# Three blocks of a macaron layer become one program per engine, and work moves across the two old block edges

### What does this kernel compute?

```python
def ffn(h, w_gate, w_up, w_down):          # bitlinear: weights -1, 0, 1 times their mean magnitude
    return bitlinear(bitlinear(h, w_gate) * bitlinear(h, w_up), w_down)

def attn(h, ...):                          # gated linear attention, 32 heads, 8 shared k and v heads
    q, k, v = rope(h @ Wq.T), rope(h @ Wk.T), h @ Wv.T
    dt = softplus(h @ Win.T + dt_bias)
    G = cumsum(dt * -exp(A_log_bias))      # per sequence of 256 tokens
    y = (causal(exp(G_i - G_j)) * (q @ k.T)) @ (v * dt)
    gate = h @ Wg.T
    return (rmsnorm(y) * gnorm_w * silu(gate)) @ Wo.T

x = x + 0.5 * ffn(layernorm(x), ...)       # x: 1024 tokens x 512
x = x + attn(layernorm(x), ...)
x = x + 0.5 * ffn(layernorm(x), ...)
```

### Which lines change?

All of it is issued as one block with one function per engine that runs the three stages one after another, with semaphores (`Handover`) for what the edges had ordered. PSUM banks and the small tiles of the norms are shared by the stages. In the first pass the high and low parts of W_k and W_g are made during the V projection; the first pass has an order of its own (`PROLOGUE`); the low parts of W_v are made between the steps of the first FFN's last product; and the first four layer norm tiles of the second FFN are made in the last pass of attention ("-" marks them: B statistics, N reciprocal root, normalize, transpose and high part, D low part).

```diff
-            for k in range(1, KT):                       # first_half, VectorE
+        def split_wv(k):
+            if 1 <= k < KT:
                 dve.wait_ge(split_hi, k + 1)
                 dve.tensor_tensor(wv_lo[:, k, :], wv_raw[:, k, :], wv_hi[:, k, :].bitcast(F32),
                                   ALU.subtract).then_inc(split_lo_dve, 1)
-            ffn.down_vector(dve)
+        ffn.down_vector(dve, split_wv)                   # step(t), then split_wv(t)
...
             ffn.down_pool(pool)                          # first_half, GpSimd
+        early.gpsimd(pool, 0)                            # low part of W_k
+        early.gpsimd(pool, 2)                            # low part of W_g
...
             for n in range(4, 8):                        # first_half, ScalarE
                 v_copy(n)
+            if n == 5:
+                early.scalar(act, 0)                     # high part of W_k
...
             for n in range(9, NV):
                 v_copy(n)
+            if n == 12:
+                act.wait_ge(g_stored, 16)
+                early.scalar(act, 2)                     # high part of W_g
...
+PROLOGUE = {
+    "tensor": steps("R0 R1 G0 G1 R2 R3 R4 R5 R6"),
+    "scalar": steps("W1 R0 R1 K0 E0 R2"),
+    "vector": steps("W1 C0 C1 A0 A1 L0 C2 L1 A2 C3"),
+    "gpsimd": steps("R0 R1 M0 M1"),
+    "sync": steps(""),
+}
...
 ORDER = {                                                # ends of the orders
-    tensor: "... T4 O3 T5 R0+ R1+ Y7 R2+ O4 T6 O5 T7 R3+ O6 O7 G0+ R4+ R5+ R6+ G1+"
+    tensor: "... T4 O3 T5 R0+ R1+ Y7 R2+ O4 T6 O5 T7 N0- N1- R3+ O6 N2- O7 N3- G0+ R4+ R5+ R6+ G1+"
-    scalar: "... Y7 T6 K0+ R2+ T7"
+    scalar: "... Y7 T6 K0+ R2+ T7 N0- N1- N2- N3-"
-    vector: "... C0+ T5 C1+ Y7 T6 X4 A0+ X5 A1+ T7 X6 L0+ C2+ L1+ A2+ C3+ X7"
+    vector: "... C0+ B0- B1- T5 C1+ Y7 B2- T6 N0- N1- X4 A0+ D0- X5 A1+ T7 B3- N2- D1- X6 N3- D2- L0+ C2+ L1+ A2+ C3+ X7 D3-"
-    gpsimd: "... M0+ Y6 W0+ W2+ R0+ R1+ Y7 M1+"
+    gpsimd: "... M0+ Y6 N0- N1- W0+ W2+ R0+ R1+ Y7 N2- N3- M1+"
...
+            if what == "W":                              # attention, ScalarE, high part of W_q
+                if n == 1 and g == 0:
+                    act.wait_ge(handover.v_ready, NV)
...
-            for t in range(HEADSTART):                   # second_ffn: head on each engine
-                norm.transpose(pe, t, t, 0)
...
+        @block.tensor                                    # and so for the other four engines
+        def _(pe):
+            half.tensor(pe)
+            attend.tensor(pe)
+            last.tensor(pe)
```

More of the change, by code:

```diff
@@ L13 @@
+from collections import namedtuple
 from contextlib import ExitStack
@@ L89, with norm_tiles, __init__ @@
 HEADSTART = NT // 2
+def norm_tiles(ctx, nc):
+    shapes = {"bn_parts": [P, NT, 6], "mean_var": [P, NT, 2], "var_eps": [P, NT], "rstd": [P, NT], "eps": [P, 1],
+              "power": [P, 1]}
+    return [ctx.enter_context(nc.sbuf_tensor(n, s, F32)) for n, s in shapes.items()]
+Stage = namedtuple("Stage", "sync gpsimd scalar vector tensor")
+Handover = namedtuple("Handover", "v_ready v_copied dt_step gt_copied g_stored")
+NV = 2 * NT
+DT_STEPS = 11
 class Norm:
-    def __init__(self, ctx, nc, tag, x, ident, hi, lo, scale, xn, banks):
-        sb = lambda n, s, d=F32: ctx.enter_context(nc.sbuf_tensor(f"{n}_{tag}", s, d))
+    def __init__(self, ctx, nc, tag, x, ident, hi, lo, scale, xn, banks, tiles):
         self.x, self.ident, self.hi_t, self.lo_t, self.scale = x, ident, hi, lo, scale
         self.xn, self.banks = xn, banks
[L102 to L107, removed]
+        self.parts, self.mv, self.var, self.rstd, self.eps, self.power = tiles
         sig = lambda n: Signal(ctx, nc, f"{n}_{tag}", 2, credit=True)
-        self.consts = ctx.enter_context(nc.semaphore(f"ln_consts_{tag}"))
         self.stat, self.aggr, self.veps, self.rstd_ready = sig("ln_stat"), sig("ln_aggr"), sig("ln_veps"), sig("ln_rstd")
@@ L182, with __init__ @@
 class FeedForward:
-    def __init__(self, ctx, nc, tag, first, x, out_scale, ident, ones, q, place, banks, after=None):
+    def __init__(self, ctx, nc, tag, first, x, out_scale, ident, ones, q, place, banks, head_banks, tiles, after=None):
         sb = lambda n, s, d=F32: ctx.enter_context(nc.sbuf_tensor(f"{n}_{tag}", s, d))
@@ L200, in __init__ @@
               for n, at in enumerate((XN, XN + 2 * KB, PROD, PROD + 2 * KB))]
-        self.norm = Norm(ctx, nc, tag, x, ident, self.x_hi, self.x_lo, X_SCALE, xn, banks["t"] + banks["u"])
+        self.norm = Norm(ctx, nc, tag, x, ident, self.x_hi, self.x_lo, X_SCALE, xn, head_banks,
+                         tiles)
         self.gate_ready, self.up_ready = sig("gate_ready"), sig("up_ready")
@@ L470, in down_pool, with down_vector @@
             self.after.rsqrt(pool, t)
-    def down_vector(self, dve):
+    def down_vector(self, dve, between=None):
         def step(t, slot):
@@ L483, in step @@
                 self.after.normalize(dve, t, slot, 2)
+            if between:
+                between(t)
         if self.after:
@@ new lines, in all_banks, with first_half, sync, gpsimd @@
+def all_banks(ctx, nc):
+    return {n: [ctx.enter_context(nc.psum_tensor(f"bank_{n}{j}", [P, HALF], F32)) for j in range(2)] for n in "tgud"}
+def first_half(ctx, nc, banks, norm, place, x, x_in, x_hi, x_lo, stats, out_scale, ident, ones, q, weights, ternary, squares_in,
+               w_v_in, w_in_in, dt_bias_in, a_log_in, v_dram, g_dram, first_loads, early, handover, v_stored):
+    sb = lambda n, s, d=F32: ctx.enter_context(nc.sbuf_tensor(n, s, d))
+    sem = lambda n: ctx.enter_context(nc.semaphore(n))
+    after_xn = [place(f"xn{n}_attn", [P, HID], F32, XT_LO + n * 2 * KB)[:, :] for n in range(2)]
+    after = Norm(ctx, nc, "attn", x, ident, x_hi, x_lo, 1.0, after_xn, banks["t"], norm)
+    ffn = FeedForward(ctx, nc, "ffn1", True, x, out_scale, ident, ones, q, place, banks, banks["t"] + banks["u"],
+                      norm, after)
+    small = RAW + 2 * MAT
+    wv_raw = place("wv_raw", [P, KT, KVH * D], F32, SPARE)
+    win_raw = place("win_raw", [P, KT, H], F32, small + 16 * KB)
+    win_hi = place("win_hi", [P, KT, P], F32R, small + 17 * KB)
+    win_lo = place("win_lo", [P, KT, P], F32R, small + 19 * KB)
+    wv_hi = place("wv_hi", [P, KT, KVH * D], F32R, Q)
+    wv_lo = place("wv_lo", [P, KT, KVH * D], F32R, small)
+    v = place("v_tiles", [P, 4, HALF], F32, GATE)
+    pre_t, g_t = place("pre_t", [H, TOK], F32, AHEAD), place("g_t", [H, TOK], F32, AHEAD + 4 * KB)
+    names = "pre mag expo one_plus ln_u back rest recip corr pos a_exp g cum".split()
+    pre, mag, e, u, ln_u, d, rest, ru, corr, pos, a, g, G = (
+        place(n, [P, NT * H], F32, INNER_LO + j * KB) for j, n in enumerate(names))
+    dt_bias = sb("dt_bias", [H, 1])
+    tri = place("tri", [P, P], F32, small + 16 * KB + KB // 2)
+    a_log = place("a_log", [P, NT * H], F32, small + 21 * KB)
+    v_bank, b = banks["g"], banks["u"] + banks["d"]
+    x_loaded = [sem(f"x_loaded{s}") for s in range(2)]
+    const_loaded, ones_ready, ln_consts = sem("const_loaded"), sem("ones_ready"), sem("ln_consts")
+    w_loaded = [[sem(f"w{m}_loaded{c}") for c in range(KT)] for m in range(2)] + [[sem("w2_loaded")]]
+    q_stored = [sem(f"q{m}_stored") for m in range(3)]
+    loaded = {n: sem(f"{n}_loaded") for n in ("tri", "wv", "win", "bias", "alog")}
+    cleared, split_hi, split_lo, split_lo_dve = map(sem, ("win_cleared", "split_hi", "split_lo", "split_lo_dve"))
+    pre_ready, pre_copied, nat_ready, act_step = map(sem, ("pre_ready", "pre_copied", "nat_ready", "dt_act_step"))
+    cum_ready, cum_copied, gt_ready = map(sem, ("cum_ready", "cum_copied", "gt_ready"))
+    v_ready, v_copied, step, gt_copied, g_stored = handover
+    dt_out = stats[:, 0:NT, :].rearrange("p t h -> p (t h)")
+    def sync(sp):
+        half = NT // 2
+        sp.dma_start(x[:, 0:half, :], x_in[:, 0:half, :]).then_inc(x_loaded[0], 16)
+        sp.dma_start(ident[:, :], squares_in[:, 0, :]).then_inc(const_loaded, 16)
+        for m in range(2):
+            for c in range(KT):
+                part = slice(c * FP, (c + 1) * FP)
+                sp.dma_start(ffn.raw[m][:, part], weights[m][:, part]).then_inc(w_loaded[m][c], 16)
+        sp.dma_start(x[:, half:NT, :], x_in[:, half:NT, :]).then_inc(x_loaded[1], 16)
+        sp.dma_start(ffn.raw[2][:, :], weights[2]).then_inc(w_loaded[2][0], 16)
+        sp.dma_start(wv_raw[:, :, :], w_v_in).then_inc(loaded["wv"], 16)
+        sp.dma_start(dt_bias[:, :], dt_bias_in).then_inc(loaded["bias"], 16)
+        for m in range(3):
+            sp.wait_ge(ffn.q_done[m].sem, ffn.q_done[m].now(0, FT))
+            sp.dma_start(ternary[m], ffn.flat(ffn.q[m])).then_inc(q_stored[m], 16)
+        sp.dma_start(win_raw[:, :, :], w_in_in).then_inc(loaded["win"], 16)
+        sp.dma_start(tri[:, :], squares_in[:, 1, :]).then_inc(loaded["tri"], 16)
+        sp.dma_start(a_log[:, :], a_log_in.partition_broadcast(P)).then_inc(loaded["alog"], 16)
```

(327 more changed lines are left out.)

902 lines of the change are left out of this document (339 added, 563 removed), and 2 rows, old and new, of the table ORDER.

### Where does the old version spend its time?

How to read it: one execution, slowest core, us unless ns; L and a number is a source line. 1 busy time by engine, 2 the same in 40 slices (tenths; PEclk the granted TensorE clock), 3 DMA queues, 4 the chain that set the end, 5 groups by cost and what they waited for, 6 DMA issues and landing times. The chain is left out here.

```text
span 1089.5 us, 16258 instructions
## 1 busy us (share of the span) xinstructions
PE 1051.6 (97%) x5234; PEld 797.7 (73%) x5234; DVE 648.1 (59%) x1331; ACT 554.3 (51%) x1465; POOL 444.3 (41%) x404
## 2 busy tenths in 40 slices
PE   4999899699999999999999999999999999989998
PEld 3444478488888888888888888888888888854443
DVE  6965632178657746855875775687477568553211
ACT  5444013277646746655664674566467457413310
POOL 1434200364626354462635545354373544224320
PEclk9999999899999999999999999999999999989999
DMA  9221043512213131230222113022221205000001
GB/s 377 97 106 63 1 145 85 156 44 77 86 53 78 40 106 41 58 125 2 78 44 102 65 33 126 1 78 54 92 78 26 73 3 196 1 1 0 1 19 58
DMA packets 36647, 78.17 MB, mean 72 GB/s; under 512 B 2112, under 2 KB 27200, under 8 KB 32480
## 3 DMA queue, kind: packets, MB, share of 16 engines
q1 hardware_dynamic: 36576, 77.28, 22.1%
HBM read 66.52 MB, written 10.75 MB: 71 GB/s over the span
## 5 line engine op out<-in xcount | busy, mean ns | idle before, releaser
L1024 POOL TENSOR_TENSOR rot_sin<-rot_sin,rotary_and_mask 128x512 f32<-128x512 f32 x80 | 103.6, 1297 | 150.0 <-ACT rot_sin L1064 150.0
L1139 DVE SCALAR_TENSOR_TENSOR prob<-s,stats,prob 128x128 f32<-128x128 f32 x384 | 105.6, 341 | 51.4 <-PE s L1177 43.6
L1154 DVE SCALAR_TENSOR_TENSOR z<-y,rinv,z 128x128 f32<-128x128 f32 x256 | 72.0, 344 | 60.3 <-POOL rinv L1041 59.4
L1177 PE MATMUL j<-wo_hi,z_t_hi 128*128 128x512 f32 x256 | 102.9, 402 | 0.0
L1177 PE MATMUL j<-wg_hi,ax_hi 128*128 128x512 f32 x256 | 102.8, 401 | 0.0
L1177 PE MATMUL r<-ax_hi,wq_hi 128*128 128x512 f32 x256 | 100.9, 394 | 0.0
L1177 PE MATMUL j<-wg_hi,ax_lo 128*128 128x512 f32 x256 | 100.0, 391 | 0.0
L1177 PE MATMUL j<-wo_hi,z_t_lo 128*128 128x512 f32 x256 | 100.0, 391 | 0.0
L1177 PE MATMUL r<-ax_hi,wq_lo 128*128 128x512 f32 x256 | 99.7, 390 | 0.0
L1177 PE MATMUL r<-ax_lo,wq_hi 128*128 128x512 f32 x256 | 99.7, 389 | 0.0
L1177 PE MATMUL j<-wg_lo,ax_hi 128*128 128x512 f32 x256 | 99.7, 389 | 0.0
(11 more groups left out here) (155 smaller groups left out, 2532.7 us busy)
## 6 DMA issues: line engine op xcount, KB each, us to landing
g_rows<-g_rows_dram SPq DMA_DIRECT2D x32, 512.0 KB, 5.1
raw_qo<-in_w_q SPq DMA_DIRECT2D x8, 1024.0 KB, 8.0
raw_g<-in_w_g SPq DMA_DIRECT2D x8, 1024.0 KB, 4.8
raw_qo<-in_w_o SPq DMA_DIRECT2D x8, 1024.0 KB, 4.9
ternary<-q SPq DMA_DIRECT2D x3, 1408.0 KB, 5.5
q<-ternary SPq DMA_DIRECT2D x3, 1408.0 KB, 9.2
v_by_head<-v_tiles SPq DMA_DIRECT2D x16, 256.0 KB, 2.3
v<-v_by_head SPq DMA_DIRECT2D x8, 512.0 KB, 4.7
```

The source lines that it names most:

```text
L1024: pool.tensor_tensor(rot_b[:, n % 2, :], rot_b[:, n % 2, :], sin, ALU.mult).then_inc(sin_done.sem, 1)
L1139: last = dve.scalar_tensor_tensor(out=p, in0=s_bank[n % 2][:, h * P:(h + 1) * P], scalar=dt(g, 2 * b + kc, h), in1=p, op0=ALU.mult, op1=AL ...
L1154: last = dve.scalar_tensor_tensor(out=zt, in0=y_bank[:, h * D:(h + 1) * D], scalar=rinv[:, n, h:h + 1], in1=zt, op0=ALU.mult, op1=ALU.mult)
L1177: last = pe.matmul(out, a(k)[i], b(k)[j], start=k == k_range[0] and n == 0, stop=k == k_range[-1] and n == 2)
```

### What were the times without the change?

| what | value |
|---|---|
| median of 3 runs | 1091.51 us (1091.49 to 1095.63) |
| profiled execution, its own time | 1091.38 us |
| span of the profile | 1089.5 us |
| PE (TensorE matmul) busy | 1051.6 us (97%) |
| DVE (VectorE) busy | 648.1 us (59%) |
| ACT (ScalarE) busy | 554.3 us (51%) |
| POOL (GpSimd) busy | 444.3 us (41%) |
| mean granted TensorE clock | 0.992 |

### What happened to the run time?

Run time went down by 1.7%.

The changed kernel takes 1074.37 us (median of 4 runs, 1074.26 to 1074.97) against 1092.0 us of the kernel before beside it: a ratio of 0.9834, with a 95% interval of 0.9818 to 0.9851, or 17.6 us less. Its profiled execution took 1074.26 us, with a span of 1072.4 us.

A forecast was written before the change was run, and what follows sets the result against it. TensorE, busy 97% of the span, was taken to bound the kernel. Gains of 12.2, 8.2 and 2.8 us make 23.2; less 5 returned, net 18 us, giving 1073 us, range 1067 to 1081.

The forecast's parts named there:

- a return of 5 us: Part of the 23.2 us gain given back: 3 to 4 us of first-pass waits and about 1.5 us in the last pass.
- The first edge: V projection to attention: with W_k and W_g split during V, R0 follows at once; 10.8 + 1.4 = 12.2 us off the path.
- The return in the first pass: First attention pass: R6, R7 and S0 come sooner than the rotation chain can follow; waits of 3 to 4 us.
- The second edge: Last O matmul to first gate product: of 9.2 us some 7.2 go, perhaps 1 more from the clock; 8.2 us.
- a wait of 1.5: Last attention pass: the low part of tile 0 on VectorE delays the transpose of tile 2 by about 1.5 us.
- The 1 us forecast for first products that no longer start on a slow clock: Start of the second FFN: first products no longer start on a slow clock; perhaps 1 us, counted within 8.2 us.
- The first FFN: W_v splits delay the norm's first tile; between the steps they fit VectorE's idle time, removing TensorE's 2.8 us wait.
- The way to a slower end: ScalarE's early splits block V copies, first-pass stalls lower TensorE's clock: about 1098 us; chance of slower 0.02.

### Why was the prediction right, and which term was off?

The main cause: the kernel became 17.6 us faster because three pieces of work were moved or reordered so that TensorE no longer stands still for them, and not because three blocks became one program. With one program per engine but all the work back in its old place the kernel took 1091.18 us, against 1091.8 of the kernel before beside it. Whether the moves would have won as much with the block edges kept was not run. The forecast, 1073 us with a range of 1067 to 1081, rested on three gains of 12.2, 8.2 and 2.8 us and a return of 5 us: 3 to 4 us of waits in the first pass of attention and 1.5 us in the last.

**The first edge, from the V projection to attention: 12.2 us forecast to leave the path.** Right. The forecast was that with W_k and W_g split during V the first R product follows at once. TensorE's first attention product begins 0.22 us after the last V product in place of 11.03 (10.8 won), and its slow matmuls (1.4 us) are gone. With this edge undone alone the kernel took 1081.94 us. The larger part of the old wait was GpSimd's order: the low part of W_k stood behind a mask that waited for rows from DRAM. With W_k still split after V, but ahead of that mask, the idle time was 2.65 us in place of 10.7, and the kernel took 1077.5 us.

**The return in the first pass: 3 to 4 us forecast; mis-sized.** The forecast was that R6, R7 and the first scores (S0) come sooner than the rotation of the R products on ScalarE and VectorE can follow. Measured 4.9 us: from the first R product to the first Y product 36.4 us pass, where the kernel before has 32.9, of which 1.4 went to slow matmuls (36.4 - 31.5). The waits themselves are 0.74 + 2.25 = 3.0 us, as forecast. What the term lacked is the clock: after the wait of 2.25 us the granted clock fell (0.67 between 228 and 232 us), and eight matmuls took 3.50 us in place of 1.8. The reason, that the gate products no longer stand between the R products, was half right. It says where TensorE stands idle: with TensorE alone in the old order (1072.97 us) the wait at S0 went, as a gate product ran ahead of S0, but R6 waited 2.48 us in place of 0.74, and the low parts that S0 needs were ready no sooner (227.13 us in place of 227.04). What made the rotations late is in part a step that the forecast did not name: ScalarE's high part of W_o (1.92 us, and with the old order 2.29 us of waiting for its load) stands in its order ahead of the rotation that R6 waits for. With that step moved three places down as well the kernel took 1070.22 us, and R6 did not wait. So it was in part luck that the waits added up to the 3 us forecast. That W_o's step delays R6 in the changed kernel itself is read from its trace, not run.

**The second edge, from attention to the second FFN: 8.2 us less a wait of 1.5, forecast 6.7.** Right: 6.8 us by the traces, and 6.1 us when the four norm tiles alone were put back behind the last pass (1080.49 us). The new wait for the third tile's transpose is there and for the reason forecast, the low part of the first tile ahead of it on VectorE (0.97 us idle for ScalarE's high part, then 0.69 us), but it is 0.85 us. The 1 us forecast for first products that no longer start on a slow clock is there too: the lead over the kernel before grows from 16.05 us at the first gate product to 17.1 at the end.

**The first FFN: 2.8 us forecast for splitting W_v between the steps.** The forecast was that the splits delay the norm's first tile and fit into VectorE's idle time between the steps of the last product. Right by the trace: the wait of 2.8 us is gone and V begins 3.1 us earlier. It was not run alone; the two other moves leave 3.1 us of the whole for it.

**The way to a slower end** was that early splits block the V copies and the first pass stalls until the clock falls. The second half happened, for 1.7 us; the first did not: the V projection took 52.0 us in both traces. In sum 12.2 + 6.8 + 3.1 - 4.9 = 17.2 us, beside 17.1 by the spans.

### What carries over to other kernels?

In this kernel, where TensorE was busy 97% of the time, the gain lay at the stage borders. A border's idle time belongs to the chain that ends last there, which may be one queue's order and no barrier: follow it back on each engine before the block structure is blamed. Look at each engine's order for the step that holds up others behind it, whether it runs (1.92 us for W_o here) or waits for its load (2.29 us in one run). And count for a wait of TensorE what the clock may add after it: 1.7 us here after 2.25.

### What did the runs show of the hardware that was not expected?

Two block edges by themselves cost 0.6 us, and by the interval at most 2.6: 1091.18 us without edges, 1091.8 us with two. And waits of nearly the same length did not always lower TensorE's clock: after 2.25 us at the first scores it fell to the 1.2 GHz level for eight matmuls in the changed kernel, and for nine in the kernel with the second FFN's norm tiles put back; after 2.26 us at the same place, in the kernel with W_k split late, the pitch stayed at 0.23 us; so it did after 2.48 us at R6 with TensorE in the old order; and in the kernel before a wait of 2.82 us in the first FFN was followed by matmuls at full pitch. The same long wait did not always cost the same either: after 10.65 us eight matmuls were slow in the kernel before, after 10.73 us fourteen in the kernel with the first edge undone. No run here tells what decides it.
